# Four cross-attention layers on one core: row statistics kept on chip until one store, some transfers reordered

**Profiler page.** One profiled execution on the slowest core, in us unless ns is written; L12 is line 12 of the kernel. 1 busy time (PEld: TensorE's weight loads), 2 busy tenths in 40 slices (PEclk: granted clock), 3 DMA queues, 4 the chain that ended last, 5 costly groups with the idle time before them and its releaser, 6 DMA issues. The chain is left out here.

```text
span 3212.1 us, 51029 instructions
## 1 busy us (share of the span) xinstructions
PE 2977.5 (93%) x17956; PEld 2728.3 (85%) x17956; DVE 1745.3 (54%) x4283; ACT 1666.0 (52%) x4136; POOL 1172.0 (36%) x987
## 2 busy tenths in 40 slices
PE   4889999999699979899999999989999999999699
PEld 4778888898588868889999999879999999999487
DVE  4779788888356674334444444453444444444431
ACT  2768788888245543444445444424444454454250
POOL 3123333232444412444545445422445444453200
PEclk7999999999889989999999999999999999999799
DMA  6444234321656648544435344356444344342111
GB/s 170 95 106 102 81 98 111 112 97 47 191 171 176 178 128 215 137 108 107 111 87 126 107 97 115 89 155 171 107 97 120 95 117 100 97 103 67 32 53 56
DMA packets 340298, 363.70 MB, mean 113 GB/s; under 512 B 203932, under 2 KB 263496, under 8 KB 340048
## 3 DMA queue, kind: packets, MB, share of 16 engines
q1 hardware_dynamic: 340048, 360.45, 42.3%
HBM read 274.45 MB, written 85.93 MB: 112 GB/s over the span
## 5 line engine op out<-in xcount | busy, mean ns | idle before, releaser
L2450 DVE TENSOR_TENSOR wide_pc_l<-wide_C,wide_pc_h 128x448 fp32r<-128x448 f32 x256 | 159.8, 625 | 382.8 <-ACT wide_pc_h L2098 382.8
L2238 PE MATMUL wide_A<-wide_ctx_h,wide_wk_l 128*128 128x376 f32 x1024 | 345.5, 337 | 0.0
L2238 PE MATMUL wide_A<-wide_ctx_l,wide_wk_h 128*128 128x376 f32 x1024 | 343.2, 335 | 0.0
L2238 PE MATMUL wide_A<-wide_ctx_h,wide_wk_h 128*128 128x376 f32 x1024 | 342.9, 335 | 0.0
L874 DVE CUSTOM_DVE_ANT_0 gqa_probs<-gqa_S,gqa_mask 112x375 f32<-112x375 f32 x512 | 278.3, 544 | 113.1 <-PE gqa_S L696 111.6
L2424 DVE SCALAR_TENSOR_TENSOR wide_k_l<-wide_A,wide_vecs,wide_k_h 128x375 fp32r<-128x375 f32 x256 | 155.4, 607 | 338.6 <-ACT wide_k_h L2067 338.6
L520 ACT ACTIVATE gqa_probs<-gqa_probs,gqa_neg_max 112x375 f32<-112x375 f32 x512 | 310.9, 607 | 13.9 <-DVE gqa_neg_max L874 13.9
L2067 ACT ACTIVATE wide_k_h<-wide_A,wide_vecs 128x375 fp32r<-128x375 f32 x256 | 146.9, 574 | 294.5 <-PE wide_A L2238 291.5
L2224 PE MATMUL wide_C<-wide_pt_h,wide_nat_l 125*128 125x448 f32 x768 | 286.2, 373 | 14.4 <-DVE wide_pc_l L2450 11.7
L704 PEld LDWEIGHTS gqa_T<-ident,gqa_probs 112*125 112x125 f32 x1536 | 232.7, 191 | 73.6 <-ACT gqa_probs L520 36.0
L509 ACT ACTIVATE gqa_pt_h<-gqa_T 125x336 fp32r<-125x336 f32 x512 | 231.0, 451 | 119.8 <-PE gqa_T L704 118.0
(11 more groups left out here) (397 smaller groups left out, 8366.7 us busy)
## 6 DMA issues: line engine op xcount, KB each, us to landing
wide_ctx_raw<-ctx_transposed SPq DMA_DIRECT2D x64, 752.0 KB, 7.0
wide_nat_raw<-in_ctx SPq DMA_DIRECT2D x64, 750.0 KB
wide_q<-wide_queries SPq DMA_DIRECT2D x64, 448.0 KB, 13.1
mha_k_s<-mha_keys SPq DMA_DIRECT2D x96, 188.0 KB, 3.1
wide_queries<-wide_pt_h SPq DMA_DIRECT2D x64, 224.0 KB, 2.8
wide_queries<-wide_pt_l SPq DMA_DIRECT2D x64, 224.0 KB, 3.4
wide_o<-wide_appended SPq DMA_DIRECT2D x64, 224.0 KB, 6.1
gqa_q_s<-gqa_queries SPq DMA_DIRECT2D x128, 84.0 KB
```

What stands on the lines that cost most here:

```text
L2238: last = pe.matmul(A[t % 2][:, 0:KEYS], l[:, c, cols], r[:, c, :], start=c == 0 and k == 0, stop=c == DC - 1 and k == 2)
L2450: vec.tensor_tensor(w_pc_l[:, c, :, cols], C[c % 2][:, 0:4 * L].rearrange("p (j l) -> p j l", j=4), w_pc_h[:, c, :, cols], ALU.subtract).t ...
```

**Timings so far.**

| what | value |
| --- | --- |
| median time of 3 runs (lowest, highest) | 3219.5 us (3216.07, 3221.88) |
| profiled execution, its time and its span | 3214.05 us, 3212.1 us |
| busy share: TensorE, VectorE, ScalarE, GpSimd | 93%, 54%, 52%, 36% |
| TensorE clock over the span | 0.965 of full |
| 60 to 97 us: TensorE busy, clock | 22.94 of 37 us, 0.77 |
| 97 to 156 us: TensorE busy, clock | 45.82 of 59 us, 0.91 |
| 156 to 216 us: TensorE busy, clock | 47.18 of 60 us, 0.89 |
| 216 to 259 us: TensorE busy, clock | 40.46 of 43 us, 1.00 |
| 321 to 401 us: TensorE busy, clock | 72.07 of 80 us, 0.96 |

**Computes.**

```python
def reference(x, ctx, mask4, mask2, ...):
    x = gqa(x, ctx, mask4, weights of L0)    # 32 heads of 16, 8 key/value heads
    x = gqa(x, ctx, mask4, weights of L1)
    x = gated(x, ctx, mask2, weights of L2)  # K, V from the layer norm of ctx
    x = wide(x, ctx, weights of L3)          # 2 attentions, 16 heads of 128, then an MLP
    return x

def gqa(x, ctx, mask, Wq, bq, Wk, bk, Wv, bv, Wo, bo, gamma, beta):
    q, k, v = x @ Wq + bq, ctx @ Wk + bk, ctx @ Wv + bv   # then split by head
    attn = softmax(q . k / 4 + mask)
    return layer_norm(merge(attn . v) @ Wo + bo + x, gamma, beta)

def gated(x, ctx, mask, Wq, Wk, Wv, Wo, gamma, beta, gate):
    a = (ctx - mean(ctx)) * rsqrt(var(ctx) + 1e-5) * gamma + beta
    ...
    return x + tanh(gate) * out
```

**Change tried.** The statistics of all eight batches now stay in a wider tile `ctx_rows`; in step 6 (counted from 0) TensorE turns them once, ScalarE copies the 48 rows into `nat`, and one transfer stores them, 500 bytes a row. The 16 small stores are gone. In the grouped stage the rows of batch 2 are loaded after the second instead of the fourth pair of stacks; the load of `Wk` and `Wv` of the second layer goes from step 0 to step 2, that of `bo` from step 1 to step 2. In the wide boundary the third context and the next `wk` block are loaded after the last query store instead of after the 29th; the split of the second query weight is shared between the first two queries; GpSimd adds `bo` only once all eight rows are normalised.

```diff
-            def store_statistics(n):
-                sp.wait_ge(rows_made, n + 1)
-                for part in range(2):
-                    sp.dma_start(scratch_stat[n, part].rearrange("(t p) -> p t", p=KT), ctx_rows[:, part],
-                                 allow_slow_non_contiguous=True).then_inc(stat_stored, 16)
+            def store_statistics():
+                sp.wait_ge(stat_copied, 1)
+                sp.dma_start(scratch_stat.rearrange("n a (t p) -> (n a t) p", p=KT), nat[0:6 * B, 0, 0:KT]).then_inc(stat_stored, 16)
...
-            store_statistics(0)
             for u in range(4):
                 store_queries(u)
             store_keys(0)
             for t in range(4):
                 load_stacks(0, t)
-            load_rows(2)
+                if t == 1:
+                    load_rows(2)
             store_context(1)
             load_wo(0, 0)
             load_norm(0)
-            store_statistics(1)
...
-                    store_statistics(n + 2)
+                if (n, 8) == statistics_at:
+                    store_statistics()
...
                 if n == 0:
                     load_wo(0, 1)
+                elif n == 1:
+                    load_wq(1)
+                elif n == 2:
+                    load_bo(1)
                     load_kv(1)
-                elif n == 1:
-                    load_bo(1)
-                    load_wq(1)
...
+            def take_statistics():
+                act.wait_ge(ctx_turned, 4 * B)
+                act.wait_ge(rows_stat, 3 * B)
+                act.wait_ge(stat_turned, 1)
+                act.activation(nat[0:6 * B, 0, 0:KT], E[0:6 * B, 0:KT], ACT.Copy).then_inc(stat_copied, 1)
...
+            def turn_statistics():
+                take("E", stat_copied, 1)
+                pe.wait_ge(rows_made, B)
+                pe.transpose(E[0:6 * B, 0:KT], ctx_rows[:].rearrange("k n a t -> k (n a t)"), ident[0:KT, 0:KT])\
+                  .then_inc(stat_turned, 1)
...
-                    elif u == 28 and i == 0:
-                        load_wk(1)
-                        load_context(2)
                 share_appended(LAYER * i)
+                if i == 0:
+                    load_context(2)
+                    load_wk(1)
...
                 pool.wait_ge(bo_landed, 16 * (i + 1))
+                pool.wait_ge(h_made, B * i + B)
                 for b in range(B):
-                    pool.wait_ge(h_made, B * i + b + 1)
                     pool.tensor_tensor(X[:, b, :], X[:, b, :], bo[:], ALU.add).then_inc(bo_added, 1)
...
-                    if u == 1:
-                        for c in range(DC):
+                    if u < 2:
+                        for c in range(2 * u, 2 * u + 2):
                             split_wx(12 * i + 1, wo_h, c, SCALE)
```

More of the change, by code:

```diff
@@ L99, in gqa_attention @@
         nat = sb("nat", [KT, 3, D])
-        ctx_stats, ctx_moments, ctx_rows = sb("ctx_stats", [KT, 6]), sb("ctx_moments", [KT, 3, 2]), sb("ctx_rows", [KT, 2, 3])
+        ctx_stats, ctx_moments, ctx_rows = sb("ctx_stats", [KT, 6]), sb("ctx_moments", [KT, 3, 2]), sb("ctx_rows", [KT, B, 2, 3])
         q_h, q_l = (sb(n, [P, 4 * L], F32R) for n in ("q_h", "q_l"))
@@ L179, in ago @@
             return m // NH, m % NH
-        (ident_made, ctx_turned, ctx_made, ctx_stored, rows_stat, rows_moment, rows_var, rows_rstd, rows_made, stat_stored,
+        (ident_made, ctx_turned, ctx_made, ctx_stored, rows_stat, rows_moment, rows_var, rows_rstd, rows_made, stat_turned, stat_copied, stat_stored,
          w_landed, w_turned, w_copied, w_stored, pad_cleared) = (sem(n) for n in (
              "ident_made", "ctx_turned", "ctx_made", "ctx_stored", "rows_stat", "rows_moment", "rows_var", "rows_rstd",
-             "rows_made", "stat_stored", "w_landed", "w_turned", "w_copied", "w_stored", "pad_cleared"))
+             "rows_made", "stat_turned", "stat_copied", "stat_stored", "w_landed", "w_turned", "w_copied", "w_stored", "pad_cleared"))
         nat_landed = [sem(f"nat_landed{u}") for u in range(2)]
@@ L189, in gqa_attention @@
         context_slots, weight_slots = (6, 8, 10, 12), (6, 12)
+        statistics_at = (B - 2, 8)
         def context_bank(n, c):
@@ L388, in _ @@
             sp.wait_ge(ctx_stored, 16 * B)
-            sp.wait_ge(stat_stored, 32 * B)
+            sp.wait_ge(stat_stored, 16)
             sp.wait_ge(w_stored, 16 * 16)
@@ L450, in finish_statistics @@
                 pool.wait_ge(rows_var, n + 1)
-                pool.tensor_tensor(ctx_rows[:, 0], ctx_rows[:, 0], minus_half[0:KT], ALU.pow).then_inc(rows_rstd, 1)
+                pool.tensor_tensor(ctx_rows[:, n, 0], ctx_rows[:, n, 0], minus_half[0:KT], ALU.pow).then_inc(rows_rstd, 1)
                 pool.wait_ge(rows_rstd, n + 1)
-                pool.tensor_tensor(ctx_rows[:, 1], ctx_moments[:, :, 0], ctx_rows[:, 0], ALU.mult).then_inc(rows_made, 1)
+                pool.tensor_tensor(ctx_rows[:, n, 1], ctx_moments[:, :, 0], ctx_rows[:, n, 0], ALU.mult).then_inc(rows_made, 1)
             pool.memset(ident[:], 0.0).then_inc(ident_made, 1)
@@ L630, in _ @@
                             context(n + 2, c)
+                    if ago(n, s, 2) == statistics_at:
+                        take_statistics()
                     for half in range(2):
@@ L806, in fill @@
                         context(n + 2, c)
+                if (n, s) == statistics_at:
+                    turn_statistics()
                 for half in range(2):
@@ L980, in row_variance @@
                 vec.wait_ge(rows_moment, 3 * n + 3)
-                if n >= 1:
-                    vec.wait_ge(stat_stored, 32 * n)
-                vec.tensor_scalar(ctx_rows[:, 0], ctx_moments[:, :, 1], 1e-5, None, ALU.add).then_inc(rows_var, 1)
+                vec.tensor_scalar(ctx_rows[:, n, 0], ctx_moments[:, :, 1], 1e-5, None, ALU.add).then_inc(rows_var, 1)
             def fill(n, s):
@@ L2543, in boundary @@
                     query(i, u)
-                    if u == 1:
-                        row(i, 4)
-                        for c in range(DC):
+                    if u < 2:
+                        for c in range(2 * u, 2 * u + 2):
                             split_wx(12 * i + 1, wo_h, wo_l, c)
+                        if u == 1:
+                            row(i, 4)
                     elif u == 2:
```

**After the run.** The kernel now needs 0.96% less time.

| | before | after |
| --- | --- | --- |
| median of 3 runs (lowest, highest), us | 3219.5 (3216.07, 3221.88) | 3190.4 (3185.44, 3193.53) |
| profiled execution, its time and its span, us | 3214.05, 3212.1 | 3185.44, 3183.2 |
| TensorE busy, us | 2977.5 | 2968.0 |
| TensorE clock over the span | 0.965 | 0.968 |

The ratio after to before is 0.9904, 95% interval [0.9879, 0.9928]: 29 us less.

A forecast was written before the change was run, and what follows sets the result against it. The prediction took TensorE to bound the kernel, idle where SyncE's single queue is late. Its terms, 5 + 9 + 10 + 4 + 4 + 7 = 39 us, were taken as 34, giving 3185 us, range 3168 to 3203.

The forecast's parts named there:

- the 5 us taken off the sum: Whole kernel: the summed gain of 39 us was taken as 34, since removed waits often show another just below them.
- Step 0, context rows loaded two pairs of stacks earlier: Grouped stage: TensorE's 11.12 us wait for batch 2's rows shrinks as their load moves ahead of two stack pairs, 5 us.
- Steps 1 and 2, forecast 9 and 10 us: Grouped stage: stores and loads leave SyncE's queue ahead of Wo, stacks and query stores, so waits shrink, 9 and 10 us.
- 4 more for the clock: Grouped stage: clock of 0.91 and 0.89, against 1.00 later, partly returns with fewer stalls, 4 us.
- The part of the term for step 2 that came from the load of bo: Grouped stage: 4.31 us leave from in front of the query store, within 10 us counted of ScalarE's 12.12 us wait.
- Step 6, forecast 4 us: Grouped stage: a similar but smaller query wait loses its small stores too, 4 us.
- The wide boundary: First wide boundary: ScalarE's 10.4 us and TensorE's 9.0 us waits shrink as context and weight loads follow the stores, 7 us.
- The forecast's own case for a slower kernel: Moved loads land late and the wide key pipeline stalls for as long as the gains, near 3228 us; chance slower 0.02.

**Why the prediction was right, and where its parts were off.**

The whole. A step is here the time from one store of new keys to the next, of which the grouped layers have one per batch. Forecast were 3185 us in a range of 3168 to 3203, and a gain of 34 us; measured were 3190.4 us and 29 us. The main cause of the gain is that 16 stores of 4-byte elements no longer stand in SyncE's single in-order queue ahead of the loads and stores that TensorE and ScalarE wait for. With the statistics kept on chip and every other transfer at its old place the kernel took 3193.5 us against 3214.5 us before, run beside it (ratio 0.9931, [0.9914, 0.9948]). That their place matters most was shown by the kernel that issues the same 16 small stores mostly in steps where the queue has slack: 0.9925, [0.9902, 0.9947], with steps 0 to 2 at 158.6 us against 172.6 before. It is not the place alone: in step 0 a context store issued ahead of a pair landed 20.7 us after its issue with the pair behind it and 17.6 us without, in two kernels otherwise alike at this point.

The total came out well in part by luck. The terms summed to 39 us, 7 of them for a boundary that gave nothing, and step 6 gave 4.6 us more than its term; the 5 us taken off the sum belonged to no step.

Step 0, context rows loaded two pairs of stacks earlier, forecast 5 us: wrong mechanism. The load was issued 7 us sooner (52.45 instead of 59.12 us), and the 11.12 us wait for it vanished, but the store of the previous context, which frees the buffer that the turned context is copied to, was issued as late as before (61.05 us, before 60.99) and landed at about 79 us, before at about 82, and TensorE waited 12.80 us for that. The step gained 3.4 us; with the stores alone removed it gained 2.8, and with the moves alone it lost 2.7. The first of two transfers that end near each other was moved, and the second became the bound.

Steps 1 and 2, forecast 9 and 10 us and 4 more for the clock: 6.16 and 11.37 us measured, 17.5 for 23; with only the stores gone it was 3.2 and 7.6. The wait in step 1 for the second half of Wo, 7.06 us, went, but the query wait behind it did not shrink, it grew from 5.25 to 7.02 us: counted from the step's start the query store landed 6.8 us sooner, and ScalarE stood ready for it 8.5 us sooner. The clock did return: 0.91 and 0.89 became 0.94 and 1.00, and TensorE's busy time fell by 2.8 us in the two steps.

The part of the term for step 2 that came from the load of bo had the wrong cause. The load took the queue 4.31 us, right behind a pair of small stores, and that was counted as gained by moving it. With the small stores gone and bo at its old place it took 0.38 us, and Wq behind it 2.05 instead of 4.85. What was read as the price of the load came from the stores ahead. With the moves of the grouped loads alone and the stores left in, the kernel gained next to nothing (0.9989, [0.9978, 1.0]): Wq then took 6.29 us right behind the stores, and the query store went out 0.4 us sooner after them.

Step 6, forecast 4 us: 8.6 us. ScalarE's wait for a query store there was 6.81 us, and all of it went, the clock of the step rising from 0.94 to 1.00. The term was sized without a row of its own and came out too small; with the stores left at their old place this step took 53.1, 51.8 and 50.3 us in three kernels, so 5.8 to 8.6 us are the stores'. It makes up for most of what steps 1 and 2 fell short.

The wide boundary, where the third context and the next wk block are loaded after the last query store, forecast 7 us: nothing. The step that failed is that a wait which ends is a gain. TensorE's 9.0 us for the last query store went, and 30 us later it waited 8.27 us for the queries of the third step, which now stood behind the moved 752 KB of context and 1 MB of wk. With the wide edits alone the kernel took 3218.1 us against 3214.5 (1.0006, [0.9994, 1.0018]). Putting wk behind those queries as well took that wait to 1.4 us, and the waits behind the split keys grew from 2.4 to 9.1 us. The forecast's own case for a slower kernel, moved loads that land late where they are now needed, was true in kind here; it took back this gain only.

Behind the grouped stage the changed kernel is 29.2 us ahead going in and 28.9 us at the end. In between the lead falls to 25 us and comes back. At the start of the gated layer TensorE's clock is lower in the changed kernel, 0.73 and 0.80 (793 to 815 and 815 to 860 us) against 0.83 and 0.86 (822 to 843 and 843 to 886 us before). But a few us there need no cause in the change: from the last key store to the second context load of the gated layer, whose instructions no kernel here changes, the time was 124.6 us before, 127.4 after and 126.2 to 128.3 in the six experiments.

The Trainium skill, "DMA: Bandwidth & Descriptors", Specifications, gives 512 bytes as the least transfer for full rate. The traces show the time to issue and not the rate, and they agree only in that very small pieces are dear: a pair of stores of 375 four-byte elements each, 3,000 bytes, took the queue 3.54 us at the start of the kernel and up to 13.20 us behind other work, and the one store of all eight batches 0.50 us. Its rows of 500 bytes are under the page's figure too, so where the line lies is not shown. The packets under 512 bytes fell from 203932 to 197916, by 6016, about the 16 x 375 elements.

**What to carry to other kernels.**

In an in-order queue, price a transfer of many tiny elements at the next transfer that an engine waits for, by how much sooner that one goes out without it, and not by its own issue time; a long issue of a plain load can come from what stands ahead, so moving that load can free nothing. Such stores cost nothing here where the queue idled and no hurried transfer followed (three groups of four in steps that stayed within 0.1 us), so looking for such a place is an alternative to packing them on chip, and it has to be checked against every consumer behind. Where a stretch has several transfers due, moving one behind another can rename the wait (9.0 us for a query store became 8.27 us for queries here): before counting it as gained, find which transfer is due next and what will stand in front of it.

**What the runs showed of the hardware that was not expected.**

The issue time of a transfer in SyncE's queue depends on what was issued before it. The same eight Wo loads took 7.36 us behind a pair of small stores and 3.68 us without; the bo load 4.31 and 0.38 us; the pair of small stores itself 1.13 us where the key stores behind it then took longer, 3.54 us at the start of the kernel and 13.20 us when it followed two loads of context rows, a context store, eight Wo loads and two small loads.

A pair of such stores also delays a transfer issued ahead of it. A context store of 752 KB with a pair 8 us behind it in the queue took 20.7 us from issue to landing, and without the pair 17.3 and 17.6 us in two kernels that have the same transfers around it.

Three groups of four such stores, 10.5 to 12.6 us of queue time each, beside the running stage lengthened no step by more than 0.1 us: steps of 43.2, 41.8 and 42.0 us against 43.2, 41.7 and 42.0.
